# Dummy products in LayerNorm waits, a moved output sum and a moved wait for the stores

### Which function is being tuned?

```python
x = depthwise_conv3x3(x, kernel with centre 0) + x            # 32 x 56 x 56 x 64
x = x + afno(ln(x, n1))                                        # rfft2, two block layers with relu, soft shrink, irfft2
x = ln(x, n2)
h = x.reshape(B, H * W, C)
x = x + galerkin(h)                                            # q, k, v; k and v normed by head; q @ (k.T @ v) / N; wo
x = ln(x, n3)
x = x + gelu(x @ w_up.T + b_up) @ w_down.T + b_down            # hidden size 512
```

### What does the change do?

In the second LayerNorm's loop, ahead of the wait for the normed groups 4, 5 and 6, TensorE makes 2, 2 and 1 products whose result nobody reads, in the bank which the next keys and values will overwrite. In the first pair's feed-forward part VectorE makes the first chunk's output before the second tap instead of behind it. SyncE's wait for all stores moves from the end of the main block to a block of its own behind the barrier that clears the semaphores.

```diff
+WAITED = {4: 2, 5: 2, 6: 1}
...
                     if t >= 5:
                         g = t - 5
+                        if g in WAITED:
+                            held = KV_BANKS[g - 1]
+                            pe.wait_ge(x3_out, groups_done + held + 1)
+                            for _ in range(WAITED[g]):
+                                pe.matmul(bank(held, 2 * P), wt["k_centre"][:, :], wt["w_down"][:, 0:2 * P], start=True, stop=True)
                         pe.wait_ge(ln2_out, groups_done + g + 1)
                         pe.wait_ge(ones_out, groups_done + g + 1)
...
                         for t in range(taps_done, taps_done + NEXT_TAPS[c]):
+                            if c == 1 and t == taps_done + 1:
+                                output(0)
                             if t == 0:
...
-                    if c >= 1 and (final or c < LN1_FROM):
+                    if c >= 1 and (final or 1 < c < LN1_FROM):
                         output(c - 1)
...
                     pair_sync(sp)
-                sp.wait_ge(stored, 16 * PAIRS * len(STORES))
...
         nc.all_engine_barrier(sems_to_clear=all_sems)
+
+        with nc.Block() as block:
+            @block.sync
+            def _(sp):
+                sp.wait_ge(stored, 16 * PAIRS * len(STORES))
```

### Where does the old version spend its time?

One profiled execution on the slowest core, in us unless ns is written; L12 is line 12 of the kernel. 1 busy time (PEld: TensorE's weight loads), 2 busy tenths in 40 slices (PEclk: granted clock), 3 DMA queues, 4 the chain that ended last, 5 costly groups with the idle time before them and its releaser, 6 DMA issues.

```text
span 354.4 us, 6958 instructions; the slowest of 8 cores (350.8 to 354.4 us)
## 1 busy us (share of the span) xinstructions
PE 329.1 (93%) x2702; PEld 212.5 (60%) x2702; DVE 238.7 (67%) x442; ACT 220.5 (62%) x451; POOL 105.6 (30%) x120
## 2 busy tenths in 40 slices
PE   0999989999989998999999999999997998999993
PEld 0579963469648885434555994349755887444431
DVE  3978477865797958998466458976599968811111
ACT  1188557860588939656645638872379948676660
POOL 2335993369114811333400001330003740100000
PEclk9999999999998999999999999999999999999998
DMA  7841061000000000001010035000000000001011
GB/s 169 272 129 59 4 148 42 0 2 2 2 0 1 4 0 2 0 0 80 0 52 27 2 95 122 0 2 2 2 0 0 4 0 2 0 0 49 31 52 54
DMA packets 4895, 12.48 MB, mean 35 GB/s; under 512 B 896, under 2 KB 3712, under 8 KB 4608
## 3 DMA queue, kind: packets, MB, share of 16 engines
q1 hardware_dynamic: 4864, 12.04, 11.7%
HBM read 5.50 MB, written 3.21 MB: 25 GB/s over the span
## 4 chain that ended last, share of the span: by engine, by line
PE 79%; DVE 11%; ACT 5%; DMA 2%; issue 2%; SPq 0%; DVEq 0%
PE ps L1163 12%; PE ps L1149 12%; PE ps L970 7%; PE ps L983 7%; PE ps L1061 5%; PE ps L1077 4%; PE ps L949 4%; PE ps L1028 3%; PE ps L1040 3%; PE ps L550 2%; PE ps L1068 2%; DMA xin<-in_x_dram 2%; PE ps L1050 2%; DVE tk L1499 2%; PE ps L1002 2%; PE ps L863 2%
## 5 line engine op out<-in xcount | busy, mean ns | idle before, releaser
L1359 ACT ACTIVATE big<-ps,up_b 128x448 f32<-128x448 f32 x112 | 60.6, 649 | 27.9 <-PE ps L1149 27.8
L1149 PE MATMUL ps<-u_sb,up_w 64*128 64x448 f32 x224 | 50.6, 560 | 2.5 <-ACT u_sb L1339 2.1
L1163 PE MATMUL ps<-big,kept_w 128*64 128x448 f32 x224 | 45.6, 546 | 0.0
L1674 POOL TENSOR_SCALAR ostage<-u_sb,second_w,y_b 128x448 f32<-128x448 f32 x14 | 18.8, 1341 | 82.8 <-DVE u_sb L1571 59.1
L1149 PEld LDWEIGHTS ps<-u_sb,up_w 64*128 64x128 f32 x224 | 22.2, 186 | 28.0 <-issue 16.5
L1233 ACT ACTIVATE big<-ps,kept_w 128x392 f32<-128x392 f32 (+1 forms) x64 | 33.1, 602 | 6.9 <-PE ps L970 6.9
L1402 DVE TENSOR_SCALAR big<-ps,kept_w 128x392 f32<-128x392 f32 (+1 forms) x64 | 36.2, 631 | 0.1
L1647 POOL TENSOR_TENSOR sx<-sx,sq 128x392 f32<-128x392 f32 (+1 forms) x14 | 14.6, 1042 | 68.7 <-DVE sq L1413 68.7
L478 DVE SCALAR_TENSOR_TENSOR x<-xin,first_w,x 128x440 f32<-128x440 f32 (+8 forms) x21 | 30.1, 1431 | 0.5
L970 PE MATMUL ps<-parts,l_w 32*128 32x392 f32 (+1 forms) x256 | 29.0, 532 | 1.0 <-DVE big L1402 1.0
L1061 PE MATMUL ps<-kv_w,flat 128*112 128x256 f32 x112 | 29.4, 388 | 0.0
(11 more groups left out here) (159 smaller groups left out, 627.7 us busy)
## 6 DMA issues: line engine op xcount, KB each, us to landing
parts<-parts SPq DMA_DIRECT2D x24, 98.0 KB, 2.2
xin<-in_x_dram SPq DMA_DIRECT2D x1, 1568.0 KB, 9.1
big<-in_prep_dram SPq DMA_DIRECT2D x1, 1345.0 KB, 12.5
out_dram<-ostage SPq DMA_DIRECT2D x2, 672.0 KB, 3.0
xin<-in_x_dram SPq DMA_DIRECT2D x1, 896.0 KB, 7.2
parts<-parts SPq DMA_DIRECT2D x8, 112.0 KB, 2.3
out_dram<-ostage SPq DMA_DIRECT2D x2, 448.0 KB, 2.4
out_dram<-ostage SPq DMA_DIRECT2D x4, 224.0 KB, 3.1
```

What stands on the lines that cost most here:

```text
L1149: pe.matmul(bank(banks[job], CH), up_w[rows, u * P:(u + 1) * P], u_sb[rows, c % U_SLOTS, :], start=True, stop=True).then_inc(up_mm, 1)
L1163: mm = pe.matmul(ps[b * C:(b + 1) * C, down_banks[c], 0:CH], wt["w_down"][:, u * C:(u + 1) * C], m_hid[:, c % 2, 2 * u + b, :], start=(u = ...
L1359: act.activation(m_hid[:, c % 2, j, :], bank(banks[job], CH), ACT.Gelu, bias=up_b[:, j // 2:j // 2 + 1]).then_inc(gelu_out, 1)
L1674: pool.tensor_scalar(ostage[:, c * CH:(c + 1) * CH], u_sb[:, c % U_SLOTS, :], col["n3_g"], y_b[:, :], ALU.mult, ALU.add).then_inc(res_out, 1)
```

### How fast was the old version?

| | us |
|---|---|
| time, median of 3 runs | 356.38 (356.19 to 358.18) |
| profiled execution, its own time | 356.74 |
| span of its slowest core (core 0), granted TensorE clock 0.993 | 354.4 |
| span of core 1, clock 1.000 | 350.9 |
| span of core 4, clock 1.000 | 350.8 |
| span of core 5, clock 0.999 | 353.1 |
| span of core 3, clock 0.993 | 352.4 |
| TensorE busy on core 0 | 329.1 (93%) |
| VectorE busy on core 0 | 238.7 (67%) |
| ScalarE busy on core 0 | 220.5 (62%) |

### What happened to the run time?

Change in run time: -1.1%.

| | before | after |
|---|---|---|
| time, median of 6 runs each | 356.39 us (356.11 to 358.18) | 352.25 us (351.99 to 353.72) |
| ratio | | 0.9893, 95% interval 0.9876 to 0.991 |
| profiled execution, its own time | 356.74 us | 353.72 us |
| span of its slowest core | 354.4 us (core 0, clock 0.993) | 351.7 us (core 2, clock 0.995) |

The kernel became 4.1 us faster, by medians. The interval reaches from 0.9% to 1.2%.

A forecast was written before the change was run, and what follows sets the result against it. TensorE was taken to bound all three places. Savings of 1.0 us (wait behind the barrier), 0.9 us (output) and 1.0 us (dummies) summed to 2.9 us, giving 353.5 us, range 352.2 to 355.6 us.

The forecast's parts named there:

- Output ahead of the second tap: First pair's feed-forward: VectorE's first output ends near 149.9 us, before TensorE asks for its bank; 0.9 us saved.
- Wait for the stores behind the barrier: Kernel end: closing barriers run while the last store is under way; 1.0 us saved, counting the new block's small barrier.
- Dummies: Second LayerNorm: unread products fill TensorE's waits and hold its clock at full; 1.0 us saved on the slowest core.
- the feared 361.8 us: Second LayerNorm: dummies outlast waits, delaying three groups per pair by 0.9 us each, nothing else saved; slower had chance 0.04.
- 1.7 us: Second LayerNorm, one core held at full clock: 0.9 us from the slow product row and as much again nearby.
- the floor: A core without a clock dip spans 353.1 against 354.4 us, so the slowest core gains only 1.0 us from dummies.

### Why was the prediction right, and which of its terms were off?

The prediction was 353.5 us, within 352.2 to 355.6 us; measured were 352.25 us, 0.05 us inside the lower edge, while single runs reach from 351.99 to 353.72 us. So it is partly luck that the median fell inside. All three mechanisms that it named acted. It summed 1.0 + 0.9 + 1.0 = 2.9 us, and 4.1 us came off; a part of the rest comes from something that it did not name, last stores that land late.

**The main cause of the measured 4.1 us is three savings of similar size that add up: the dummies, the output ahead of the second tap, and the wait behind the barrier.** Alone, the dummies gave 1.5 us (356.79 to 355.32 us), the moved wait 1.05 us (to 355.74 us) and the moved output 1.1 us (to 355.65 us), 3.7 us in all; the whole change without the dummies stood at 353.83 us. Counted by stretches it is 1.4 us for the output, 1.1 us for the wait, 1.5 us off the longest span for the dummies and 0.3 us between the end of the span and the device time, 4.3 us beside the measured 4.1 us. But only about half of what the dummies gave comes from the clock, for which they were put in.

**Output ahead of the second tap: foretold 0.9 us, measured 1.4 us in the span.** VectorE now makes the first output before a tap of the convolution, so that the bank for TensorE's next hidden product is free earlier. The step that failed is the size. It was taken as the wait of 1.09 us that the trace showed ahead of the eighth product's weight load, less a little. But in the trace before, the seventh product's weights start to load at 151.20 us and the eighth's at 152.59 us, 1.39 us apart. Once the output is out of the way, both load in one row of 0.30 us. The idle time leaves out the seventh's load of 0.29 us, with which the eighth's now overlaps. The stretch from the mix to the second pair became 72.9 - 71.5 = 1.4 us shorter on all eight cores. That the taps behind it would not be delayed in a way that costs was right: no later stretch grew.

**Wait for the stores behind the barrier: foretold 1.0 us, measured 1.1 us inside the span.** The barrier of 1.1 us and a block end of 0.2 us now run beside the store; the new block adds 0.2 us. From the landing of the last store to the end of the span 1.53 us passed before and 0.39 us after. On cores whose store landed 1.9 us after its issue the tail (last output to end of the span) went from 3.5 to 2.3 us. The tail of 4.8 us on the slowest core before came from a store that SyncE awaited for 2.9 us, where five of the eight cores waited 1.6 us, and moving the wait does not take such lateness off: with the wait moved alone a core still waited 1.5 us for a late store.

**Late stores, which the prediction left out.** In the four profiles without dummies the last store landed 2.6 to 3.3 us after its issue on 16 of 32 cores, and after 1.9 us on the others. Each of the 16 has a DMA packet of 16 KB of instructions that started 0.26 to 0.93 us after the store's issue, and the store landed 1.4 us (1.39 to 1.45) after that packet's end. On the other 16 cores this packet started 3.3 us or more ahead of the issue, or 1.6 us or more behind it. So the fetch of instructions is what makes the store late. In the two profiles with dummies the last such packet started 3.8 to 7.0 us ahead of the issue on all 16 cores, and none of the stores was late (1.9 to 2.0 us). That the dummies moved the fetch, by lengthening TensorE's stream of instructions, fits this, but no kernel with the fetch moved and nothing else was run.

**Dummies: foretold 1.0 us on the slowest core, measured 1.5 us alone.** Products that nobody reads fill TensorE's waits in the second LayerNorm, so that its clock is not lowered behind them. They fitted the waits as said: the second LayerNorm took 25.09 us on undisturbed cores with and without them, so they delay nothing, and the feared 361.8 us, from dummies that outlast the waits, had no ground. Before, it took 26.1 to 26.2 us in 3 of 16 cases, with TensorE's granted clock, as a mean of its levels 1.2 and 2.4 GHz, at 0.84 from 104 to 108 us and at 0.73 from 108 to 112 us on core 0, right behind waits of 1.14 and 0.95 us. The four profiles without dummies have 13 such cases among 64, the two with them none among 32. That is 0.9 to 1.1 us for each dip, where the prediction had 1.7 us: it doubled the 0.9 us by which one row of products had grown, and did not compare the stretch itself with that of an undisturbed core, where TensorE still waits 0.36 us for the third group. The slower products took up that wait. The error went the other way in the step from one core to eight. The prediction took core 5, which had no dip and a span of 353.1 us in the one profiled execution, as the floor; but that core had a late store (2.6 us to its landing), so it was no floor. The clocks recorded for each core in each run say more: without the dummies, 221 of 480 are under 0.997, with them 7 of 144. In 28 of 32 runs of the kernel before, the core that ended last was one of those. The time is that of the slowest of eight cores, and a low clock that is found in 46% of the core records nearly always finds one of them. The median of the longest span fell from 354.55 to 353.1 us with the dummies alone.

Not all of that is the clock. Over the 32 profiled cores without dummies the dips cost 0.4 us a core on average and the late stores 0.5 us; the mean span of all cores over the runs fell by 0.9 us (352.8 to 351.9 us) with the dummies alone, which needs both. An estimate for the slowest core: the 32 spans are set to the kernel before (1.4 us added where the output was moved, 1.1 us where the wait was), and the longest of eight drawn at random is 354.4 us at the median. Without the dips it is 0.8 us less, without the late stores 0.6 us less, without both 1.4 us less. So about half of the 1.5 us is the mechanism that the prediction named, somewhat less than its 1.0 us, and half is the late stores.

The Trainium skill, "TensorE: Matmul & The Clock Gate", section "The HAM clock gate", says that the clock gate switches between these two levels by how busy TensorE has been, and that its monitor isn't in step with the kernel. The traces agree in that eight cores with the same code and the same waits are hit or not: a product row of 1.03 us on one core takes 1.91 us on another.

**Chances.** The prediction gave 0.68 to a change within 1% and 0.28 to a gain of more. Measured is a gain of 1.07%, and its interval (0.9% to 1.2%) reaches across that bound.

### What carries over to other kernels?

Where the time is that of the slowest of several cores, look for disturbances that hit each core rarely: the trace of one execution shows few, but the clocks of all cores over all runs show how often the core that ends last has one. Waits of about a microsecond on TensorE, as the 1.14 and 0.95 us here, can be filled with products that nobody reads; check first, in the trace, that each ends before the awaited data come. In the kernels with the added products the last packet of instructions came 3.8 to 7.0 us ahead of the last store, without them between 3.9 us ahead and 3.4 us behind it. So before a gain is put down to what an edit was meant for, compare the other stretches and the landing times of the last DMAs too. For a wait on a bank, compare the starts of the product ahead of it and of the held one, since the idle time between them leaves out the weight load that would have overlapped. A wait for the last store costs less behind the closing barrier than ahead of it, here by 1.1 us, about what the barrier takes.

### What did the runs show of the hardware that had not been expected?

- The last store of 224 KB lands 1.9 to 2.0 us after its issue on 32 of 48 profiled cores and 2.6 to 3.3 us on 16. On these 16 and on no other, a packet of 16 KB of instructions (0.9 to 1.5 us) starts within 0.3 to 0.9 us behind the issue, and the landing follows its end by 1.4 us.
- The time less the longest span is 2.3 us at the median of the runs before (32 runs), 2.25 and 2.36 us with dummies or output alone, but 1.9 to 2.0 us in all three kernels with the moved wait. So that change also gives 0.3 us outside of what the span shows.
- The first pair's stretch through the transform, the layers on frequencies and the inverse (first transposes to `rows_back`) took 46.95 to 47.98 us from core to core, before and after, while the second pair's always took 47.0 us. This 1 us is now among what tells the cores apart: after, cores 0 and 1 are both at clock 1.000 and end at 348.6 and 349.8 us. Its cause wasn't sought.
- Dips of the clock also come elsewhere: the slowest core after had a clock of 0.86 from 30 to 42 us and began its transposes at 40.4 us, where the others did at 37.9 to 38.6 us; and with the wait moved alone one core took 74.6 us instead of 72.9 us from the first mix to the second pair.
